# PE's loop takes the first chunk in as well, with fewer zeros in it, and DVE's loop holds seven chunks

**Profiler page.** How to read it: one execution, slowest core, us unless ns; L and a number is a source line. 1 busy time by engine, 2 the same in 40 slices (tenths; PEclk the granted TensorE clock), 3 DMA queues, 4 the chain that set the end, 5 groups by cost and what they waited for, 6 DMA issues and landing times. The chain is left out here.

```text
span 1932.3 us, 312106 instructions
## 1 busy us (share of the span) xinstructions
PE 1866.8 (97%) x135565; PEld 1683.7 (87%) x135565; DVE 1654.2 (86%) x10006; ACT 934.6 (48%) x5636; POOL 957.4 (50%) x4368
## 2 busy tenths in 40 slices
PE   8999999999999999999999999999999999999998
PEld 6888888888888888888888888888888888888887
DVE  4888888888888888888888888888888888888887
ACT  2444444444444444444444444444444444444453
POOL 3454545455545454554545554545454545455544
PEclk7999999999999999999999999999999999999999
DMA  2000000000000000000000000000000000000000
GB/s 73 3 2 2 2 2 2 2 2 2 2 2 2 2 2 2 2 2 2 2 2 2 2 2 2 2 2 2 2 2 2 2 2 2 2 2 2 2 2 3
DMA packets 74895, 7.78 MB, mean 4 GB/s; under 512 B 73984, under 2 KB 74112, under 8 KB 74624
## 3 DMA queue, kind: packets, MB, share of 16 engines
q1 hardware_dynamic: 74736, 7.38, 2.8%
q10 hardware_dynamic: 144, 0.20, 0.0%
HBM read 5.45 MB, written 2.10 MB: 4 GB/s over the span
## 5 line engine op out<-in xcount | busy, mean ns | idle before, releaser
L225 PE MATMUL o_ps<-h_pad,wh_sb 128*32 128x2 f32 x32768 | 483.7, 174 | 0.0
L215 PE MATMUL rec_ps<-v_sb,spikes 128*2 128x64 f32 x16400 | 466.4, 219 | 5.8 <-DVE spikes L331 3.8
L215 PE MATMUL f_ps<-wh_sb,h_pad 128*8 128x64 f32 x16384 | 423.0, 220 | 49.8 <-DVE h_pad L373 47.1
L225 PE MATMUL pair_ps<-h_pad,wh_sb 128*32 128x2 f32 x32768 | 465.4, 172 | 0.0
L225 PEld LDWEIGHTS pair_ps<-h_pad,wh_sb 128*32 128x32 f32 x32768 | 431.1, 111 | 0.0
L429 ACT ACTIVATE tf<-rec_ps 128x4 f32<-128x4 f32 x1024 | 177.8, 174 | 510.7 <-DVE rec_ps L337 510.7
L215 PE MATMUL i_ps<-wh_sb,h_pad 128*8 128x64 f32 x16384 | 419.7, 219 | 2.8 <-issue 2.8
L225 PEld LDWEIGHTS o_ps<-h_pad,wh_sb 128*32 128x32 f32 x32768 | 398.2, 108 | 0.0
L215 PEld LDWEIGHTS f_ps<-wh_sb,h_pad 128*8 128x8 f32 x16384 | 238.5, 89 | 131.6 <-DVE h_pad L373 105.3
L215 PEld LDWEIGHTS rec_ps<-v_sb,spikes 128*2 128x2 f32 x16400 | 248.9, 83 | 72.9 <-DVE spikes L331 5.0
L465 POOL TENSOR_TENSOR drive<-decay,wy 128x4 f32<-128x4 f32 x1024 | 208.0, 203 | 169.3 <-DVE wy L317 73.6
(11 more groups left out here) (77 smaller groups left out, 2470.6 us busy)
## 6 DMA issues: line engine op xcount, KB each, us to landing
x_load<-x SPq DMA_DIRECT2D x257, 8.0 KB, 1.6
out<-out_unit SPq DMA_DIRECT2D x256, 8.0 KB, 1.4
wx_sb<-wx SPq DMA_DIRECT2D x1, 1024.0 KB, 4.9
wh_sb<-wh SPq DMA_DIRECT2D x1, 1024.0 KB, 7.0
eye_sb<-eye SPq DMA_DIRECT2D x1, 256.0 KB, 3.2
v_sb<-v SPq DMA_DIRECT2D x1, 256.0 KB, 3.5
noteye_sb<-noteye SPq DMA_DIRECT2D x1, 256.0 KB, 4.0
wt_sb<-wt SPq DMA_DIRECT2D x1, 256.0 KB, 5.7
```

The costliest lines, as they stand in the source:

```text
L215: last = nc.tensor.matmul(ps[C * j:C * j + rows, 0:HB], left(k), w[:, k, lo:lo + HB], start=start and k == 0, stop=k == HALVES - 1, skip_g ...
L225: last = nc.tensor.matmul(ps[C * j:C * (j + 1), m, cols], w[:, k, lo:lo + C], right(k), start=start and m == 0 and k == 0, stop=k == HALVE ...
```

**Old kernel.**

| | us |
|---|---|
| median of 3 runs | 1935.38 |
| lowest, highest run | 1935.29, 1937.73 |
| profiled execution: its time | 1934.12 |
| profiled execution: its span | 1932.3 |
| PE busy | 1866.8 (97%) |
| DVE busy | 1654.2 (86%) |
| POOL busy | 957.4 (50%) |
| ACT busy | 934.6 (48%) |

**Computes.**

```python
def lstm_step(h, c, x_t):
    a = x_t @ Wx + b + h @ Wh            # (2, 1024): gates i, f, o, g
    c = sigmoid(f) * c + sigmoid(i) * tanh(g)
    return sigmoid(o) * tanh(c), c       # y = x + h over all steps

def spike_step(u, s, y_t):
    a = clip(alpha, exp(-1/5), exp(-1/25))
    u = a * (u - s) + (1 - a) * (y_t @ W.T + s @ (V * (1 - eye)))
    return u, (u > 1)                    # out = y + s over all steps
```

**Change tried.** PE's loop now begins at step 0, and the written-out first chunk is gone, with its zeros; so the first pass also makes recurrent products and a product of y, on tensors that DVE has set to zero (`v_sb`, `wt_sb`, `y_new`). Semaphores begin four steps higher, so that the first pass finds its waits met. V and W are loaded to `v_raw` and `wt_raw`; POOL prepares V there, each part behind a scan of the first chunk, and writes the two halves of `v_sb` when the first pass's recurrent products are done; DVE writes `wt_sb` when the first pass's product of y is done. The zeros of the loop's last step are gone. Ahead of the loop there are 14 and 2 zeros instead of 17 and 4, and at the end, between the last recurrent products, there are 2 after each of the first four. DVE's loop holds 7 chunks instead of 4. The hunks that are left out rename `v_sb` and `wt_sb` as loaded to `v_raw` and `wt_raw`, remove `first_set`, and shift waits on `y_ready`, `wy_summed`, `wy_ready`, `i_taken`, `o_turned` and the `_set` semaphores by four.

```diff
@@ -25,11 +25,12 @@
 LAG = STEPS + 1
-EARLY = 1
-WARM_UPS, WARM_SEEDS, WARM_COLS = 17, 4, 512
-DVE_CHUNKS, DVE_FIRST, ACT_CHUNKS = 4, 3, 8
+EARLY = LAG
+WARM_UPS, WARM_SEEDS, WARM_TAIL, WARM_COLS = 14, 2, 2, 512
+DVE_CHUNKS, DVE_FIRST, ACT_CHUNKS = 7, 3, 8
 KB = HALVES * BATCH
 ALPHA_LO = float(np.exp(-1.0 / 5.0))
 ALPHA_HI = float(np.exp(-1.0 / 25.0))
...
@@ -250,28 +252,26 @@
                                             start=k == 0, stop=k == HALVES - 1, skip_group_check=True)
             return last
-        def pe_zeros(n, cols=WARM_COLS):
+        def pe_zeros(ps, n):
             for i in range(n):
-                nc.tensor.matmul(rec_ps[0:C, 0:cols], idle_bf[:, 0:C], idle_bf[:, 0:cols], start=True, stop=True,
+                nc.tensor.matmul(ps[0:C, :], idle_bf[:, 0:C], idle_bf[:, :], start=True, stop=True,
                                  skip_group_check=True)
         def pe_y(pe, t0):
-            pe.wait_ge(y_ready, t0)
-            pe.wait_ge(wt_ready, HALVES)
-            pe.wait_ge(o_turned, t0)
+            pe.wait_ge(y_ready, t0 + STEPS)
+            pe.wait_ge(o_turned, t0 + STEPS)
             product(yfo_ps, ROWS, lambda k: y_new[:, k, :], wt_sb, True).then_inc(wy_summed, STEPS)
-        def pe_next(pe, s, t0, first=False):
+        def pe_next(pe, s, t0):
             if s == 0:
                 pe.wait_ge(x_doubled, t0 + 2 * STEPS)
-                pe.wait_ge(i_taken, t0)
+                pe.wait_ge(i_taken, t0 + STEPS)
                 pe_x(gi_ps, G, (0,))
             if s == 1:
                 pe_x(gi_ps, G, (1,)).then_inc(g_multiplied, STEPS)
-                if not first:
-                    pe.wait_ge(wy_ready, t0)
+                pe.wait_ge(wy_ready, t0 + STEPS)
                 pe_x(yfo_ps, F).then_inc(f_multiplied, STEPS)
             if s == 2:
                 pe.wait_ge(f_taken, t0 + STEPS)
@@ -279,36 +279,30 @@
                 pe.wait_ge(g_turned, t0 + STEPS)
                 pe_x(gi_ps, I).then_inc(i_multiplied, STEPS)
-        def pe_rec(pe, s, vv, zeros=0, lstm=True):
+        def pe_rec(pe, s, vv, lstm=True):
             pe.wait_ge(s_ready, vv + 1 + EARLY)
             if lstm:
                 pe.wait_ge(forget_parts, 2 * (vv + LAG + 1))
-            pe_zeros(zeros)
             product(rec_ps, BATCH, lambda k: spikes[:, k, (s - 2) % STEPS, :], v_sb, True).then_inc(rec_summed, 1)
-        def pe_lstm(pe, t0, s, first=False):
+        def pe_lstm(pe, t0, s):
             t, at, slot = t0 + s, BATCH * s, last_h(s)
-            def gate_set(signal, n):
-                if first and s == 0:
-                    pe.wait_ge(first_set, n)
-                elif s == 0:
-                    pe.wait_ge(signal, t0)
+            def gate_set(signal):
+                if s == 0:
+                    pe.wait_ge(signal, t0 + STEPS)
             pe.wait_ge(h_ready, t + 1)
-            gate_set(f_set, 1)
+            gate_set(f_set)
             product(f_ps, ROWS, lambda k: h_left(slot, k, at), wh_sb, False, F).then_inc(f_summed, 1)
-            gate_set(i_set, 2)
+            gate_set(i_set)
             product(i_ps, ROWS, lambda k: h_left(slot, k, at), wh_sb, False, I).then_inc(i_summed, 1)
-            if first and s == 0:
-                pe.wait_ge(g_doubled, 2)
-            gate_set(g_set, 4)
+            gate_set(g_set)
             product_unit(g_ps, lambda k: h_of(slot)[:, k, :], wh_sb, G, slice(at, at + BATCH)).then_inc(ig_parts, 1)
-            gate_set(o_set, 3)
+            gate_set(o_set)
             product_unit(o_ps, lambda k: h_of(slot)[:, k, :], wh_sb, O, slice(at, at + BATCH)).then_inc(o_summed, 1)
...
@@ -382,7 +376,9 @@
                 k = s - 2
                 dve.wait_ge(wt_in, 16)
                 dve.wait_ge(alpha_ready, 2)
-                nc.vector.scalar_tensor_tensor(out=wt_sb[:, k], in0=wt_sb[:, k], scalar=0.5, in1=oma_row[:, :],
+                dve.wait_ge(wy_summed, STEPS)
+                nc.vector.scalar_tensor_tensor(out=wt_sb[:, k], in0=wt_raw[:, k], scalar=0.5, in1=oma_row[:, :],
                                                op0=ALU.mult, op1=ALU.mult).then_inc(wt_ready, 1)
         def dve_rest(dve, s, t0, spiking, ending, lstm=True):
...
@@ -588,21 +584,32 @@
             pool.wait_ge(first_seeded, GATES)
             pool_x(pool, 0)
             pool.wait_ge(bias_doubled, 3)
             pool.wait_ge(eye_in, 16)
+            pool.wait_ge(c_ready, 1)
             for k in range(HALVES):
                 nc.gpsimd.tensor_tensor(eye_sb[:, k], eye_sb[:, k], a_row[:, :], ALU.mult).then_inc(v_parts, 1)
             pool.wait_ge(v_in, 16 * 2)
-            nc.gpsimd.tensor_tensor(v_sb[:], v_sb[:], noteye_sb[:], ALU.mult).then_inc(v_parts, 1)
+            pool.wait_ge(c_ready, 2)
+            nc.gpsimd.tensor_tensor(v_raw[:], v_raw[:], noteye_sb[:], ALU.mult).then_inc(v_parts, 1)
             pool_rows_bias(pool, f_next, 0, f_taken, f_next_ready, 0)
             pool.wait_ge(alpha_ready, 2)
             pool.wait_ge(v_parts, HALVES + 1)
+            pool.wait_ge(c_ready, 3)
             for k in range(HALVES):
-                nc.gpsimd.tensor_tensor(v_sb[:, k], v_sb[:, k], oma_row[:, :], ALU.mult).then_inc(v_parts, 1)
+                nc.gpsimd.tensor_tensor(v_raw[:, k], v_raw[:, k], oma_row[:, :], ALU.mult).then_inc(v_parts, 1)
             pool_unit_bias(pool, g_next, 0, g_turned, g_next_ready, 0)
-            pool_rows_bias(pool, i_next, 1, i_taken, i_next_ready, 0)
+            pool_rows_bias(pool, i_next, 1, i_taken, i_next_ready, 0, STEPS)
             pool.wait_ge(v_parts, 2 * HALVES + 1)
-            nc.gpsimd.tensor_tensor(v_sb[:], v_sb[:], eye_sb[:], ALU.subtract).then_inc(s_ready, 1 + EARLY)
-            pool_unit_bias(pool, o_next, 1, o_turned, o_next_ready, 0)
+            pool.wait_ge(rec_summed, STEPS)
+            nc.gpsimd.tensor_tensor(v_sb[:, 0], v_raw[:, 0], eye_sb[:, 0], ALU.subtract).then_inc(v_parts, 1)
+            pool_unit_bias(pool, o_next, 1, o_turned, o_next_ready, 0, STEPS)
+            pool.wait_ge(v_parts, 2 * HALVES + 2)
+            nc.gpsimd.tensor_tensor(v_sb[:, 1], v_raw[:, 1], eye_sb[:, 1],
+                                    ALU.subtract).then_inc(s_ready, 1 + EARLY - STEPS)
+            pool.wait_ge(wt_ready, HALVES)
             pool_chunk(pool, False, True, STEPS)
             with chunk_loop(mybir.EngineType.Pool, 2 * STEPS) as t0:
                 pool_chunk(pool, True, True, t0, 4 * t0 - 2 * 16)
@@ -637,7 +644,9 @@
             nc.vector.memset(scan_add[:, :, 0], 1.0).then_inc(setup, 1)
             nc.vector.memset(spikes[:, :, 0:STEPS - 1, :], 0.0).then_inc(setup, 1)
             nc.vector.memset(h_pad[:, :, :, :], 0.0).then_inc(setup, 1)
-            dve.wait_ge(setup, 5)
+            for zeros in (v_sb, wt_sb, y_new):
+                nc.vector.memset(zeros[:, :, :], 0.0).then_inc(setup, 1)
+            dve.wait_ge(setup, 8)
             dve.wait_ge(small_in, 16)
             nc.vector.tensor_scalar(h_of(STEPS), by_half(cond_sb), 2.0, None, ALU.mult).then_inc(setup, 1)
@@ -647,19 +656,24 @@
                 a_unit[:, :].rearrange("p (k b) -> p k b", b=BATCH),
                 a_raw.unsqueeze(2).to_broadcast([128, HALVES, BATCH]), ALPHA_LO, ALPHA_HI,
                 ALU.max, ALU.min).then_inc(setup, 1)
-            dve.wait_ge(setup, 9)
+            dve.wait_ge(setup, 12)
             for signal in (h_ready, u_ready):
                 nc.vector.sem_inc(signal, 1)
-            for n, (ps, gate) in enumerate(((f_ps, 0), (i_ps, 1))):
+            for signal in (s_ready, y_ready, wy_ready, i_taken, o_turned):
+                nc.vector.sem_inc(signal, STEPS)
+            for n, (ps, gate, signal) in enumerate(((f_ps, 0, f_set), (i_ps, 1, i_set))):
                 dve.wait_ge(first_seeded, n + 1)
                 nc.vector.scalar_tensor_tensor(out=ps[:, 0:HB], in0=raw_fi[:, gate, :], scalar=2.0, in1=ps[:, 0:HB],
-                                               op0=ALU.mult, op1=ALU.add).then_inc(first_set, 1)
-            for n, (ps, gate, times) in enumerate(((o_ps, 1, 2.0), (g_ps, 0, 4.0))):
+                                               op0=ALU.mult, op1=ALU.add).then_inc(signal, STEPS)
+            for n, (ps, gate, times, signal) in enumerate(((o_ps, 1, 2.0, o_set), (g_ps, 0, 4.0, g_set))):
                 dve.wait_ge(first_seeded, n + 3)
+                if n:
+                    dve.wait_ge(g_doubled, 2)
                 nc.vector.scalar_tensor_tensor(
                     out=ps, in0=raw_go[:, gate, :].unsqueeze(2).to_broadcast([128, HALVES, ROWS]), scalar=times,
-                    in1=ps, op0=ALU.mult, op1=ALU.add).then_inc(first_set, 1)
+                    in1=ps, op0=ALU.mult, op1=ALU.add).then_inc(signal, STEPS)
             dve_scan(dve, 0, 0, False)
             dve_behind_scan(dve, 0, False, False, True)
             dve_scan(dve, 0, STEPS, True)
...
@@ -686,30 +700,27 @@
         def _(pe):
             pe.wait_ge(idle_ready, 1)
-            for i in range(WARM_UPS):
```

(56 more changed lines are left out.)

**Outcome.** The kernel needs nearly the same time, 0.36% more.

The changed kernel is slower: 1942.64 us, median of 7 runs, against 1935.38 us before, a ratio of 1.0036 with a 95% interval of 1.0024 to 1.0047.

A forecast was written before the change was run, and what follows sets the result against it. The prediction took the recurrence from h to F's product to bound the steady part. Edges 3.0 plus start 5.6 minus V's 1.3 made 7.3 us less: 1928 us, range 1922 to 1934.

The forecast's parts named there:

- The bound: Steady part: the recurrence bounds it, not PE's sum of work; h releases F's product, and F's products start 1.84 us apart.
- The zeros: Last step of PE's loop: they stand behind O's product, off the path; removing them only makes PE wait longer, worth nothing.
- The forecast's way to a slower time: Steady part: without zeros PE's clock falls to half; 50 steps at 2.50 us give near 1968 us; chance of slower 0.08.
- The start: PE's first two chunks: the loop from step 0 meets new code once, 16.07 + 7.4 instead of 29.04 us, 5.6 less.
- The price of V: First pass: V's last subtraction moves behind its last recurrent product and delays the next one, 1.3 us back.
- DVE's edges: DVE's loop edges, on the path: 0.11 us each, falling from 63 to 36, 3.0 us less.
- The end: Last recurrent products: zeros there may give half a microsecond, left to the range and not in the sum.

**Why the prediction was wrong.**

**The main cause.** The forecast was 7.3 us faster, 1928 us; the kernel became 7.3 us slower, 1942.64 us. It overlooked an instruction that the change puts into the recurrence. PE's loop now begins at step 0, so its waits at a chunk's first step compare with t0 + 4 instead of t0, and the sum takes a register instruction of PE's sequencer. The wait on f_set is written behind the wait for h, so the register instruction itself waits for h, and F's product, the first that a new h releases, comes behind it: 0.136 us after h's end instead of 0.056, once in each chunk. The first steps of 253 chunks took 490.1 instead of 474.7 us. With the two waits in the other order, and nothing else changed, the kernel took 1925.12 us, 0.9950 of the time before, and the gap was 0.056 us again.

**The step that failed.** The forecast held that PE's work off the path from h to F costs nothing, and took only the zeros for what the change does there in the steady part. The bound was named rightly: h releases F. But the sum had no term for the waits that now compare with t0 + 4: it put the way from h to F's product at what it was before, and that way grew by 0.080 us in each chunk. The first steps of 253 chunks together took 15.4 us longer. Nothing that an engine is seen to do grew in that step; the cost is in the sequencer, which the page does not count as busy, and it shows only as a later start behind h.

**The zeros.** That their removal costs nothing was right. With the zero matmul put back into the changed kernel it took 1943.41 us, and F's product started 0.136 us behind h in the median, as without it. The forecast's way to a slower time, that the clock falls to half without them, did not happen. The windows of the kernel after (us of the window, PE busy with its matmuls, granted clock, DMA share, GB/s):

```profile
9.00:25.00 16.00, 11.13 (x539) 0.56 0.13 44
...
1000.00:1015.00 15.00, 13.93 (x1081) 1.00 0.02 2
```

In the steady part the granted clock stays 1.00, the level of 2.4 GHz, with PE busy 13.93 of 15 us; it was 0.50, the level of 1.2 GHz, from 11 to 27 us, a stretch in which PE stops for code, and once more behind the last product. Before, too, the steady part had 1.00.

**The start.** Right in kind, and in size in this pair of traces. The forecast had a first pass of 16.07 us through new code and a second of 7.4 us, with 1.3 us more for V, the recurrent weights, which POOL finishes only behind the first pass's recurrent products. The trace has 16.14 us from step 0 to step 4 and 8.56 us from step 4 to step 8, 24.70 where the two chunks took 29.04 us before. The other traces scatter: 24.83 and 25.42 us for two kernels with the loop from step 0, 28.47 and 27.39 us for two without. The price of V was expected as a late recurrent product; but that product starts at 26.66 us with PE busy up to then, and it is DVE that waits 0.53 us, in step 4, for POOL's y, which stands behind V in POOL's order. Step 0 also began 0.8 us earlier, at 9.35 us; it began at 9.30 us in the kernel before with DVE's seven chunks alone, so this is not shown to come from PE's change. That the passes wait for code is read from PE's stops with nothing to wait for (seven before step 8, 7.3 us in all; four after, 4.7 us, all in the first pass) and from the traffic of code: one queue carried 0.10 MB of instructions instead of 0.15 MB, in 6 packets instead of 9. With DVE's loop alone changed, that queue had its 9 packets. The Trainium skill's page "Advanced Engine Details and Errata", section "ISA Cache", gives a line of that cache as 16 KB, 256 instructions; the packets agree, at some 16 KB each.

**DVE's edges.** Right in kind, too large: 3.0 us was forecast for 27 edges fewer. An edge still costs 0.12 us with seven chunks, but the loop of seven alone, in the kernel before, gave 1933.26 us, 2 us less with an interval of 0.9980 to 1.0000 of the time before. In its trace the first steps took 2.2 us less and the three others 2.2 us more.

**The end.** The forecast left half a microsecond to the range; 2.6 us came. A stop of 1.98 us in the first of the last recurrent products is gone, and the later ones take 0.41 instead of 0.61 us with zeros between them: the granted clock was half from 1925.4 us on before, and full up to 1939.3 us, behind the last product, after. Why the stop went was not tried; that the code now lies otherwise in the instruction cache is only argued.

**The sum.** Start 5.3 and end 2.6 us less, steady part 16.3 us more: 8.4 us more in the profiled span. A gap 0.080 us longer in 253 chunks is 20.2 us. Against it, 27 edges of DVE fewer are worth 3.2 us at 0.12 us each, or the 2.2 us that the seven chunks alone took off the first steps. And 63 of the first steps before had a gap of 0.07 to 0.09 us already, 1.9 us in all: in these the sequencer's wait on f_set ended 10 to 34 ns after h, because the sequencer was through with the loop's edge less than 0.1 us before h ended, and F's product started 0.107 us after that wait began. That leaves, as an estimate, 15.1 to 16.1 us; 15.4 were measured. With the waits exchanged none of the 253 first steps has such a gap; whether the zeros or the order of the waits made them was not separated.

With the two waits exchanged, the rest of the change did what was hoped of it. From that kernel's trace, start 5.0, steady part 1.9 and end 2.4 us less than before; its time, 1925.12 us, lies inside the range that was forecast, 1922 to 1934 us. The end gave more than the sum had, and the steady part less. The missing term, 17.5 us by that exchange, is more than the 14.6 us between forecast and outcome.

**What to carry to other kernels.**

Where a semaphore releases the critical product, put every wait that needs a register computed, and every wait that is met early, in front of the one that comes last, so that the sequencer has nothing left to do when it comes. A shift of all wait values by a constant is not free: look in the built program, or among the sequencer's instructions in the trace, for a register instruction between the last wait and the work that it releases. And measure the gap from the end of the releaser to the start of the released, step by step; busy times and idle times hide 0.08 us that recur 255 times.

**What the runs showed of the hardware.**

A register instruction of 36 ns behind the releasing wait delays the matmul by 0.080 us; a wait that is an instruction of its own, 51 ns in the profile, by 0.107 us more when it stands behind h as well (1979.02 us with both in each chunk). The loop's compare and branch took 223 ns on PE in the median; the Trainium skill's page "Advanced Engine Details and Errata", section "Control Flow Timing", has about 108 ns, and here the measurement decides. It ended before h did in every chunk; but before, where the wait on f_set stands behind it, that wait was late by 10 to 34 ns in 63 of 255 chunks.
